# Layer 1 of a two-layer vision block: its four scan directions paired by the source of their tokens

## The edit

Directions 1 and 2 exchange their FLIP_W: pair (0, 1) is now the two of plain tokens, pair (2, 3) the two of reversed rows. TensorE turns the four in that order, ScalarE copies directions 0 and 1, VectorE first adds up x1 and then copies directions 2 and 3. TensorE waits for both early copies ahead of the first gates and for both late ones ahead of the second. In `by_pixel` the odd direction of a pair now takes its two kinds in the opposite order.

```diff
-FLIP_W = (False, False, True, True)
+FLIP_W = (False, True, False, True)
...
-            pe.wait_ge(dp_ready, 1)
-            turn_tokens(0, 0)
-            turn_tokens(2, 0)
-            pe.wait_ge(dp_ready, 2)
-            turn_tokens(0, 1)
-            pe.wait_ge(dd_ready, 1)
-            turn_tokens(1, 0)
-            pe.wait_ge(dd_ready, 2)
-            turn_tokens(1, 1)
-            turn_tokens(2, 1)
-            turn_tokens(3, 0)
-            turn_tokens(3, 1)
-
-
-            def tokens_ready(d):
-
-                pe.wait_ge(odd_ready if d % 2 else even_ready, d // 2 + 1)
+            for n in range(2):
+                pe.wait_ge(dp_ready, n + 1)
+                turn_tokens(0, n)
+                turn_tokens(1, n)
+            for n in range(2):
+                pe.wait_ge(dd_ready, n + 1)
+                turn_tokens(2, n)
+                turn_tokens(3, n)
...
-            tokens_ready(0)
-            tokens_ready(1)
+            pe.wait_ge(early_ready, 2)
             gates(0)
-            tokens_ready(2)
-            tokens_ready(3)
             pe.wait_ge(x1_ready, 1)
+            pe.wait_ge(late_in, 2)
             gates(1)
...
-                for kind in range(KINDS):
+                for n in range(KINDS):
                     for d, b in zip((2 * g, 2 * g + 1), banks):
+                        kind = n ^ d % 2
                         for h in range(2):
                             col = token_phase(d, kind, h)
                             r = R - 1 - col if FLIP_W[d] else col
...
-            for d in (0, 2):
+            for d in (0, 1):
                 act.wait_ge(turned[d], 2)
-                fn(tokens_in(d), tokens_out(d), ACT.Copy).then_inc(even_ready, 1)
+                fn(tokens_in(d), tokens_out(d), ACT.Copy).then_inc(early_ready, 1)
...
-            for d in (1, 3):
+            dve.wait_ge(x1_in, 1)
+            v.scalar_tensor_tensor(out=x1[:], in0=bank(X1_BANK), scalar=b_x1[:], in1=half(y, 0), op0=ALU.add,
+                                   op1=ALU.add).then_inc(x1_ready, 1)
+            for d in (2, 3):
                 dve.wait_ge(turned[d], 2)
-                v.tensor_copy(tokens_in(d), tokens_out(d)).then_inc(odd_ready, 1)
-                if d == 1:
-                    dve.wait_ge(x1_in, 1)
-                    v.scalar_tensor_tensor(out=x1[:], in0=bank(X1_BANK), scalar=b_x1[:], in1=half(y, 0), op0=ALU.add,
-                                           op1=ALU.add).then_inc(x1_ready, 1)
+                v.tensor_copy(tokens_in(d), tokens_out(d)).then_inc(late_in, 1)
```

More of the change, by code:

```diff
@@ L264, in build @@
         (xprod_ready, f2_ready, xn_ready, plain_ready, down_ready, dp_ready, dd_ready, x1_in, x1_ready,
-         even_ready, odd_ready) = map(sem, [
+         early_ready, late_in) = map(sem, [
             "xprod_ready", "f2_ready", "xn_ready", "plain_ready", "down_ready", "dp_ready", "dd_ready",
-            "x1_in", "x1_ready", "even_ready", "odd_ready"])
+            "x1_in", "x1_ready", "early_ready", "late_in"])
         (conv_ready, xc_ready, z_ready, zs_ready, b_in, c_in, bs_ready, bc_ready, dt_in) = map(sem, [
```

## The computation

```python
def _ss2d(x, ...):
    xi, z = jnp.split(x_tokens @ in_w, 2, axis=-1)
    xc = silu(depthwise_conv3x3(xi) + conv_b)
    Bs, Cs = jnp.split(xc @ xproj_w, 2, axis=-1)
    dt = jax.nn.softplus(Bs @ dt_w + dt_b)
    y = dt * jnp.sum(Bs * Cs, axis=-1, keepdims=True) + xc * D
    y = y * silu(z)
    return _ln(y, nrm_g, nrm_b) @ out_w

xs = jnp.concatenate([x, jnp.flip(x, axis=(2, 3)), jnp.flip(x, axis=(3,)), jnp.flip(x, axis=(2,))], axis=0)
out = _ss2d(_ln(xs, ln1_g, ln1_b), ...)
o1, o2, o3, o4 = jnp.split(out, 4, axis=0)
agg = (o1 + jnp.flip(o2, axis=(2, 3)) + jnp.flip(o3, axis=(3,)) + jnp.flip(o4, axis=(2,))) / 4.0
x = agg + shortcut        # then a layer norm and an MLP
```

## Baseline

| | us |
|---|---|
| median of three runs | 75.97 (75.82 to 76.01) |
| the profiled execution, its own time | 75.62 |
| its span on the slowest core | 73.8 |
| TensorE busy (PE) | 65.2 (88%) |
| ScalarE busy (ACT) | 44.9 (61%) |
| VectorE busy (DVE) | 36.6 (50%) |
| spans of the eight cores | 72.9 to 73.8 |
| granted TensorE clock of the cores, share of full | 0.990 to 1.000 |

### One profiled run, no edit

One profiled execution on the slowest core, in us unless ns is written; L12 is line 12 of the kernel. 1 busy time (PEld: TensorE's weight loads), 2 busy tenths in 40 slices (PEclk: granted clock), 3 DMA queues, 4 the chain that ended last, 5 costly groups with the idle time before them and its releaser, 6 DMA issues.

```text
span 73.8 us, 1810 instructions; the slowest of 8 cores (72.9 to 73.8 us)
## 1 busy us (share of the span) xinstructions
PE 65.2 (88%) x760; PEld 38.9 (53%) x760; DVE 36.6 (50%) x104; ACT 44.9 (61%) x77; POOL 6.7 (9%) x16
## 2 busy tenths in 40 slices
PE   5999997996998979999999999999898899979540
PEld 2575984562684837744856455434424335478310
DVE  4600529157488132343986001650998993794030
ACT  3305992458766496256972924825979899437930
POOL 7100770480000000000000000000000000000000
PEclk9999999999999999999999999999999999999999
DMA  0969997100000000000000000000000000000002
GB/s 9 209 125 291 366 303 269 62 9 0 0 0 13 0 0 0 0 0 0 0 0 4 0 9 0 0 9 0 0 0 0 0 9 0 0 0 9 0 0 80
DMA packets 1400, 3.28 MB, mean 44 GB/s; under 512 B 288, under 2 KB 800, under 8 KB 1392
## 3 DMA queue, kind: packets, MB, share of 16 engines
q1 hardware_dynamic: 1248, 3.02, 14.5%
q10 hardware_dynamic: 144, 0.15, 0.7%
HBM read 3.02 MB, written 0.15 MB: 43 GB/s over the span
## 4 chain that ended last, share of the span: by engine, by line
PE 61%; ACT 22%; DVE 9%; issue 2%; ACTq 1%; DVEq 0%
PE ps L504 8%; PE ps L349 6%; PE ps L309 5%; PE ps L495 5%; PE ps L534 3%; PE ps L313 3%; PE ps L458 3%; PE ps L519 3%; ACT dt L745 3%; PE ps L513 2%; PE ps L594 2%; PE ps L485 2%; PE ps L406 2%; DVE d_plain L923 2%; ACT L789 2%
## 5 line engine op out<-in xcount | busy, mean ns | idle before, releaser
L504 PE MATMUL ps<-x_tok,pack_d_sb 64*64 64x288 f32 x96 | 7.0, 412 | 0.1
L349 PE MATMUL ps<-xa,pack_q_sb 128*32 128x288 f32 x48 | 6.4, 406 | 0.5 <-DVE xb L839 0.5
L302 PE MATMUL ps<-idle 128*128 128x128 f32 x46 | 6.7, 283 | 0.0
L349 PE MATMUL ps<-xb,pack_q_sb 128*32 128x288 f32 x48 | 6.4, 407 | 0.0
L302 PEld LDWEIGHTS ps<-idle 128*128 128x128 f32 x46 | 5.8, 191 | 0.9 <-issue 0.6
L972 DVE SCALAR_TENSOR_TENSOR yb<-xc,pack_c_sb,zs 128x576 f32<-128x576 f32 x4 | 3.2, 815 | 5.9 <-ACT xc L737 5.9
L504 PEld LDWEIGHTS ps<-x_tok,pack_d_sb 64*64 64x64 f32 x96 | 3.2, 132 | 3.5 <-issue 2.2
L737 ACT ACTIVATE xc<-ps,pack_c_sb 128x576 f32<-128x576 f32 x4 | 3.0, 741 | 3.3 <-PE ps L504 3.3
L309 PE MATMUL ps<-const-bfloat16-1.0 128*128 128x512 bf16 (+1 forms) x12 | 4.2, 518 | 0.8 <-PEq L1198 0.8
L313 PE MATMUL ps<-sq,mean 128*128 128x288 f32 x12 | 3.9, 433 | 0.6 <-ACT sq L713 0.5
L745 ACT ACTIVATE dt<-ps,pack_c_sb 128x576 f32<-128x576 f32 x4 | 2.7, 738 | 2.5 <-PE ps L519 2.5
(11 more groups left out here) (198 smaller groups left out, 137.4 us busy)
## 6 DMA issues: line engine op xcount, KB each, us to landing
pack_r_sb<-pack_r SPq DMA_DIRECT2D x1, 966.5 KB, 9.5
pack_d_sb<-pack_d SPq DMA_DIRECT2D x1, 544.0 KB, 10.9
pack_q_sb<-pack_q SPq DMA_DIRECT2D x1, 424.0 KB, 6.7
pack_c_sb<-pack_c SPq DMA_DIRECT2D x1, 373.5 KB, 11.3
pack_b_sb<-pack_b SPq DMA_DIRECT2D x1, 330.0 KB, 5.6
pack_x_sb<-pack_x ACTq DMA_DIRECT2D x1, 144.0 KB, 2.4
pack_x_sb<-pack_x SPq DMA_DIRECT2D x1, 144.0 KB, 2.3
out<-fin SPq DMA_DIRECT2D x2, 72.0 KB, 1.7
```

What stands on the lines that cost most here:

```text
L302: mm(ps[:, b, 0:P], idle[:], idle[:], start=True, stop=True)
L349: last = mm(bank(CONV_BANK[g], HALF, slice(C * t, C * (t + 1))), weights[:, k, a], (xb if a else xa)[:, HH * c + k:HH * (c + 1) + k, 0:G], ...
L504: last = mm(bank(2 * SLOT[d] + kind, HALF, part_rows(h)), w_conv[rows, k, block], window(d, k)[rows], start=(begins and k == 0), stop=(k = ...
```

## Expected

The prediction put TensorE on the chain of waits at both the turn and by_pixel. A front gain of -0.65 and a back loss of +1.75 gave +1.1 us, so 77.0 us, range 75.7 to 77.7.

## Timing with the edit

The kernel now needs 1.5% more time.

| | us |
|---|---|
| before, median of four runs | 75.89 (75.81 to 76.01) |
| after, median of four runs | 77.16 (76.81 to 77.27) |
| ratio, 95% interval (the two medians alone give 1.0167) | 1.0147 (1.0116 to 1.0178) |
| span of the slowest core, before and after | 73.8 and 75.3 |
| TensorE busy, before and after | 65.2 and 67.3 |

The changed kernel is slower by 1.27 us. The granted clock is between 0.987 and 1.000 on all cores of the profiled execution, where it was 0.990 to 1.000 before, so the clock has no part in it. Four of the 18 executions of the changed kernels under Experiments were slower by 0.8 to 1.5 us, with one core longer than the rest, and the medians given there leave them out.

The account below looks back on a forecast made before the run.

Parts of the forecast that it names:

- The rate of a call: by_pixel: four places used twice run at about 62 ns a record, so a call costs 1.0 us, 0.5 more, five times.
- What of it reached the end: Behind by_pixel: first call delays centring about 0.4 us, four others the last sum 2.0; after slack, path grows about 1.75.
- The turn: Layer 1's turn: both early directions need plain tokens alone, so everything behind the first gates moves forward by about 0.65 us.
- The four records of turns behind the last transposed block: Layer 1's turn: TensorE has four records left after 38.57 instead of eight and is free at about 39.1.
- The late copies: Layer 1's turn: VectorE, with x1 first, copies until about 40.0, in time for second gates, at 40.59 before.
- The rival: by_pixel: matmuls on one place overlap like those on two, leaving only the front gain, 75.3 us; chance of faster 0.13.

## Afterwards

### Why the prediction was right, and where it was off

**The main cause.** `by_pixel` multiplies blocks of 64 contraction rows by 32 output rows. A place is where such a block lies in TensorE's array: one half of the contraction rows with one quarter of the output rows, eight places in all. The change makes two directions with opposite width flips share a pair, and the mirror of one then sends both to the same places. A call of eight matmuls, 16 records in the trace, now uses four places twice each instead of eight once. Each half and each quarter is used as often as before; only their combinations repeat. A call went from 0.72 to 1.17 us, five calls are in the layer, and the path from the first centring (the matmuls that subtract the mean) to the end grew by 1.77 us (12.92 to 14.69). With the changed kernel's places put back to eight it took 75.36 us instead of 77.16; with four places put into the kernel before it took 77.53 instead of 75.80. Neither edit touches which directions share a pair, whether a block is read mirrored, or the turn. Both also change the order of the two data blocks of a direction, and that order alone, changed on four places, moved a call by 0.02 us (1.17 to 1.19).

**The rate of a call.** The prediction took it from another block form: 64x32 blocks at 32 ns a record with eight places, 64x64 blocks at 62 ns with four. (The 64x64 row read 1.66 us for 24 records, 69 ns by plain division; 62 comes out once the 0.18 us that a run takes beyond its records, 0.69 less 16 times 32 ns, is taken off.) The step was that what counts is the number of places in use, whatever the block's size. That held: 0.45 us more in the first call against 0.5 forecast, and the four others took 4.00 us where they had ended within 2.10 (62.39 to 64.49), 1.90 more against 2.0. The Trainium skill, page "TensorEngine Tiling (Array Packing)", section "Tiling Modes", lists eight tiles for 64x32 and four for 64x64 and says that tiles work independently; the trace agrees, with eight records started together in a call on eight places and four in a call on four.

**What of it reached the end.** The first call's delay was partly taken up by the centring behind it, which went from 1.76 to 1.62 us because it no longer waited for VectorE's last input. The last sum of by_pixel had stood ready for 0.39 us before VectorE took it (64.49 to 64.88), and TensorE's next matmuls on the path had begun 0.52 us after it (65.01); now both follow it at once (66.55, 66.60). From these matmuls to the end the path takes 0.07 us more (6.31 to 6.38). So of 2.35 us more in the calls (0.45 + 1.90), 0.14 and 0.52 were absorbed and 0.07 came on top: 1.76, where the chain has 1.77. The forecast was 1.75, out of 2.5 in the calls. That it is so close is in part luck: the calls were put 0.15 too high, and what the waits would absorb about as much too high.

**The turn.** The forecast was a gain of 0.65 us, since the first gates would no longer wait for ScalarE's copy of a direction whose turn needs the reversed rows. That wait did go, but the size was off: the gain was 0.52 us. The terms that were too small are at TensorE, and each is read here in its own execution. The four records of turns behind the last transposed block were put at 0.53 us (38.57 to 39.1) and took 0.61 (38.93 to 39.54). From there to the first gates the gain of 0.65 left 0.13 us (39.10 to 39.23), and the gap was 0.18 (39.54 to 39.72); the same 0.18 stood ahead of the gates before the change. Together that is the 0.13 us that the gain fell short. The late copies were read as in time for the second gates. They ended at 40.40, and the second gates, which began at 40.54, were held for 0.08 us; the convolution's first taps behind them still began 0.51 us earlier than before, counted from the start of the turn, so this cost next to nothing.

**The rival.** The strongest way to a faster kernel was that two matmuls on one place overlap as those on two do, leaving the turn's gain alone and 75.3 us. The gain alone was then measured, at 75.36 us with eight places. The overlap was refuted by windows of 0.25 us over a call: four records at a time start on four places, eight on eight.

**The sum.** -0.52 + 1.77 = +1.25 us by the trace and +1.27 by the medians (75.89 to 77.16), where the forecast was -0.65 + 1.75 = +1.1, or 77.0 us.

### What to carry to other kernels

When blocks of a matmul share the array, count the distinct places that a run of them uses, by contraction rows and output rows, for each index map and mirror that the change touches: doubling up on half of the places took a record from 32 to 62 ns and a call from 0.72 to 1.17 us, with the same number of matmuls of the same size. A map that spreads one stage can stack another: making the function that gives the places (`token_phase`) the same for even and odd directions gave by_pixel its eight places back and left the gates and the lone taps with four, for 78.76 us in all. The stretch here was bound by TensorE for most of its length and passed on 1.77 of the 2.35 us, so price the calls first and the waits that absorb them after. Where a wait for another engine goes, the engine's own work and gap (0.61 and 0.18 us here) set the new start, and both belong in the sum.

### What the runs showed of the hardware beyond the expectation

TensorE isn't held up by a matmul whose place is taken: a later one can start first. The changed kernel's trace shows it where two calls of by_pixel meet, the one on `sqs` first in the program and the one on `dt` behind it:

```profile
64.24 1.10 PE L585 MATMUL ps<-sqs,pack_c_sb 64*32 64x288 f32 x12
64.94 0.43 PE L585 MATMUL ps<-dt,w_out 64*32 64x288 f32 x2
65.17 0.41 PE L585 MATMUL ps<-sqs,pack_c_sb 64*32 64x288 f32 x2
65.21 1.34 PE L585 MATMUL ps<-dt,w_out 64*32 64x288 f32 x14
```

Two records of the later call start at 64.94, 0.23 us ahead of the last two of the earlier one (65.17). By the index maps the later call uses two places that the earlier one leaves free. All eight cores show the same order, and so does the kernel before with four places put into it. The description of the kernel says that TensorE works through its program in order; for the starts of matmuls that isn't so here.

Within a call it shows too. With both directions of a pair taking their data blocks in the same order, the first four matmuls of a call lie on two places only, and yet four records started together and the call took 1.19 us, against 1.17 with four different places at its head; a strict hold at the third was expected to make it 1.65. That these four records lie on four places is inferred: a record doesn't name its place, but within a call on four places no more than four ever started together.

The Trainium skill, page "TensorE: Matmul & The Clock Gate", section "Part 3: Packing small matmuls — row/col tiling", has matmuls start and end strictly in program order. The starts at 64.94 and 65.17 are against it, and the measurement decides. In what order the two records that one f32 matmul leaves in the trace go was not tested.
